# Two pairs of banks for the last early maxima, and the last key rows on ScalarE

## The diff under test

The last two units of the early maxima get different pairs of banks: the ninth (number 8) banks 5 and 6, the tenth banks 3 and 4. The ninth waits for ScalarE's last rows out of banks 5 and 6; the tenth waits, as the ninth did before, for eight reads. The second half of the last key rows is moved by ScalarE instead of VectorE. The two groups of zeros (2 and 5) ahead of the two units go, and two more (6 instead of 4) stand behind them.

```diff
--- before.py
+++ after.py
@@ -85,7 +85,7 @@
 
 
 BUSY_BEFORE_SCORES = 1, 4
-BUSY_BEFORE_TURN, BUSY_BEFORE_MAXIMA = (8, 4), (5, 4)
+BUSY_BEFORE_TURN, BUSY_BEFORE_MAXIMA = (8, 4), (5, 6)
 AT_QKV, AT_OUT, AT_EXPERTS, AT_LINEAR = range(4)
 
 
@@ -707,7 +707,8 @@
                 take_values(dve, i // HALF)
                 if layer:
                     t["first_maxima"].maximum(dve, 7)
-                leave_second(dve, i)
+                if layer == 0 or i < len(order) - 1:
+                    leave_second(dve, i)
         if layer:
             t["first_maxima"].maximum(dve, 8)
             t["first_maxima"].maximum(dve, 9)
@@ -935,6 +936,11 @@
                 leave_first(act, i)
         if layer == 0:
             sizes_of(act)
+        else:
+            act.wait_ge(selected, 2 * len(order))
+            last = len(order) - 1
+            nc.scalar.activation(rows_of(last, 1), psum[:, select_bank(last, 1):select_bank(last, 1) + 2, 0:width(last)],
+                                 ACT.Identity, bias=t["ones_column"][:]).then_inc(second_left, 1)
 
     def sizes_of(act):
 
@@ -1064,9 +1070,7 @@
             if layer and i == 2 * HALF:
                 t["first_maxima"].scores(pe, 5)
         if layer:
-            keep_busy(nc, t, 2, 2)
             t["first_maxima"].scores(pe, 8)
-            keep_busy(nc, t, 2, 5)
             t["first_maxima"].scores(pe, 9)
 
     return Project(Stage(sync, scalar, vector, gpsimd, tensor), ln, normalise, transpose, copy, product, round_high, lower, select,
@@ -1327,7 +1331,7 @@
     UNITS = [(0, 2, 512, 256, (0, 2)), (0, 3, 512, 512, (0, 1)), (0, 3, 512, 512, (1, 2)),
              (0, 1, 256, 256, (0, 2)), (2, 2, 256, 256, (0, 2)), (2, 3, 256, 256, (0, 2)),
              (0, 0, 0, 256, (0, 2)), (1, 1, 0, 256, (0, 2)), (1, 2, 0, 256, (0, 2)), (1, 3, 0, 256, (0, 2))]
-    BANK = 3
+    BANKS = [3] * 8 + [5, 3]
 
     def __init__(self, nc, sem, t):
         self.nc, self.t = nc, t
@@ -1340,7 +1344,11 @@
         needed = 2 if n < 3 else HALF + 2 if n < 6 else 2 * HALF + 2
         pe.wait_ge(t["first_left1"], needed)
         pe.wait_ge(t["second_left1"], needed)
-        if n:
+        if n == 8:
+            pe.wait_ge(t["first_left1"], 3 * HALF)
+        elif n == 9:
+            pe.wait_ge(self.read, 8)
+        elif n:
             pe.wait_ge(self.read, n)
         if n == 3:
             pe.wait_ge(t["low_done1"], HALF + 2)
@@ -1351,13 +1359,13 @@
                 skip = seen_by_all(1) * part
                 for half in range(2):
                     at = slice(ROWS * half, ROWS * half + ROWS)
-                    nc.tensor.matmul(t["psum"][:, self.BANK + half, 0:(a1 - a0) * keys].rearrange("p (a c) -> p a c", c=keys)[:, :, keys - width + skip:],
+                    nc.tensor.matmul(t["psum"][:, self.BANKS[n] + half, 0:(a1 - a0) * keys].rearrange("p (a c) -> p a c", c=keys)[:, :, keys - width + skip:],
                                      t["eyes"][at, part], t["later_keys"][1][at, part:part + 1, skip:].to_broadcast([ROWS, a1 - a0, width - skip]),
                                      start=part == 0, stop=False, skip_group_check=True)
         for a in range(a0, a1):
             for half in range(2):
                 at = slice(ROWS * half, ROWS * half + ROWS)
-                last = nc.tensor.matmul(t["psum"][:, self.BANK + half, (a - a0) * keys:(a - a0 + 1) * keys],
+                last = nc.tensor.matmul(t["psum"][:, self.BANKS[n] + half, (a - a0) * keys:(a - a0 + 1) * keys],
                                         t["qT"][1][at, 0, 0, a, j * P:(j + 1) * P].bitcast(F32R),
                                         t["kT"][at, 0, a, k0:k0 + keys].bitcast(F32R),
                                         start=not masked, stop=True, skip_group_check=True)
@@ -1369,7 +1377,7 @@
         which, j, _, keys, (a0, a1) = self.UNITS[n]
         dve.wait_ge(self.made, n + 1)
         dst = t["third_tops"][:, :, a0:a1, j] if which == 2 else t["tops"][:, 0, which, :, a0:a1, j]
-        self.nc.vector.reduce_max(dst, t["psum"][:, self.BANK:self.BANK + 2, 0:(a1 - a0) * keys].rearrange("p h (a q) -> p h a q", q=keys),
+        self.nc.vector.reduce_max(dst, t["psum"][:, self.BANKS[n]:self.BANKS[n] + 2, 0:(a1 - a0) * keys].rearrange("p h (a q) -> p h a q", q=keys),
                                   axis=AX_X).then_inc(self.read, 1)
 
 
```

## The program it belongs to

```python
x = L0_attn_x                                        # (4, 1024, 256), 16 heads of 16
x = x + layernorm(L0_attention(layernorm(x)))        # causal softmax
x = x + layernorm(L0_experts(layernorm(x)))          # 16 experts, 4 chosen per token
x = x + layernorm(L1_attention(layernorm(x)))        # below
x = x + layernorm(L1_linear(layernorm(x)))           # binarised weight

def L1_attention(h):
    q, k, v = split(h @ w_qkv + b_qkv)
    scores = einsum(q, k) / hd + slopes * (key - query)
    scores = where(key <= query, scores, lowest)
    return (softmax(scores) @ v) @ w_proj + b_proj
```

## Baseline

| what | value |
|---|---|
| median of 3 runs | 372.43 us |
| the profiled execution | 372.15 us, span 370.4 us on its slowest core |
| cores | 368.0 to 370.4 us, granted clock 0.993 to 0.997 |
| TensorE matmul | 344.5 us busy, 93% |
| VectorE | 250.0 us busy, 68% |
| ScalarE | 165.4 us busy, 45% |
| chain that ended last | PE 80%, DVE 9%, ACT 7%, issue 2% |
| zeros (line 482) on TensorE | 84 matmuls, 25.2 us |

### Profiler output for the unedited kernel

The page is one execution under the profiler, slowest core; times in us unless marked ns, Lnnn a source line. Parts: engine busy times, 40 slices in busy tenths (PEclk is TensorE's granted clock), DMA queues, the critical chain, the costliest instruction groups (busy, mean ns, idle before and its releaser), DMA issues.

```text
span 370.4 us, 6709 instructions; the slowest of 8 cores (368.0 to 370.4 us)
## 1 busy us (share of the span) xinstructions
PE 344.5 (93%) x2701; PEld 198.6 (54%) x2701; DVE 250.0 (68%) x434; ACT 165.4 (45%) x236; POOL 62.4 (17%) x110
## 2 busy tenths in 40 slices
PE   8999998989899899999999999999999899998974
PEld 3464544544334343346788886668665344444652
DVE  3477599889788988315755963364767888886242
ACT  1345403565665657995110122321242267668522
POOL 8213760041100203324002110000200000000032
PEclk9999999999999999999999999999999999999988
DMA  6326000010000640200996482000002000000001
GB/s 162 107 45 194 1 2 5 2 29 16 15 14 4 161 113 20 61 15 24 223 245 162 114 247 65 0 2 0 2 0 58 2 2 4 4 0 4 2 0 57
DMA packets 19100, 20.23 MB, mean 55 GB/s; under 512 B 4429, under 2 KB 14733, under 8 KB 19070
## 3 DMA queue, kind: packets, MB, share of 16 engines
q1 hardware_dynamic: 17726, 18.20, 18.8%
q0 software_dynamic: 1344, 1.61, 1.6%
HBM read 17.39 MB, written 0.64 MB: 49 GB/s over the span
## 4 chain that ended last, share of the span: by engine, by line
PE 80%; DVE 9%; ACT 7%; issue 2%; POOL 1%; DMA 1%; POOLq 0%; SPq 0%; DVEq 0%; ACTq 0%
PE psum L1223 14%; PE psum L1769 11%; PE psum L1210 8%; ACT prob L1249 6%; PE psum L981 6%; PE psum L1183 6%; PE psum L1145 5%; PE psum L1781 5%; DVE tops L1272 5%; PE psum L998 5%; PE psum L1030 4%; PE psum L482 4%; PE psum L1546 4%; PE psum L1916 1%; PE psum L1155 1%
## 5 line engine op out<-in xcount | busy, mean ns | idle before, releaser
L1249 ACT ACTIVATE prob<-psum 128x1024 f32<-128x1024 f32 (+3 forms) x128 | 110.2, 894 | 72.2 <-PE psum L1210 70.6
L1272 DVE TENSOR_REDUCE tops<-psum 128x2 f32<-128x1024 f32 (+3 forms) x110 | 121.5, 1144 | 16.4 <-PE psum L1183 15.9
L1223 PE MATMUL psum<-prob,val 128*32 128x512 f32 (+7 forms) x640 | 61.6, 465 | 1.0 <-ACT prob L1249 0.9
L1210 PE MATMUL psum<-qT,kT 64*128 64x512 f32 (+7 forms) x320 | 55.8, 389 | 2.5 <-DVE tops L1272 1.5
L1183 PE MATMUL psum<-kT,qT 64*128 64x512 f32 (+3 forms) x264 | 50.0, 403 | 1.1 <-ACT prob L1249 1.1
L523 POOL TENSOR_SCALAR shifted<-moments 128x2 f32<-128x2 f32 (+1 forms) x18 | 4.0, 221 | 191.4 <-DVE moments L505 98.1
L1210 PEld LDWEIGHTS psum<-qT,kT 64*128 64x128 f32 x320 | 28.1, 189 | 12.7 <-DVE tops L1272 7.1
L1667 ACT ACTIVATE prob<-psum 128x256 f32<-128x256 f32 x22 | 8.5, 385 | 57.8 <-PE psum L1769 57.8
L1312 POOL DMA_DIRECT2D norm<-heads x32 | 15.8, 501 | 87.4 <-ACT heads L1258 87.2
L981 PE MATMUL psum<-normT,w_qkv 128*128 128x512 f32 (+2 forms) x80 | 28.1, 480 | 1.4 <-ACT normT L886 0.7
L1183 PEld LDWEIGHTS psum<-kT,qT 64*128 64x128 f32 x264 | 23.3, 187 | 11.2 <-ACT prob L1249 5.4
(11 more groups left out here) (139 smaller groups left out, 424.2 us busy)
## 6 DMA issues: line engine op xcount, KB each, us to landing
prob<-in_w_in SPq DMA_DIRECT2D x14, 256.0 KB, 4.9
prob<-in_w_down SPq DMA_DIRECT2D x14, 128.0 KB, 5.1
w_qkv<-in_w_in SPq DMA_DIRECT2D x6, 256.0 KB, 4.2
norm<-heads POOLq DMA_DIRECT2D x32, 32.0 KB, 1.8
scratch<-in_w_down SPq DMA_DIRECT2D x8, 128.0 KB, 4.2
w_qkv<-in_w_qkv SPq DMA_DIRECT2D x1, 768.0 KB
x<-in_x SPq DMA_DIRECT2D x2, 256.0 KB, 2.9
w_qkv<-in_w_qkv SPq DMA_DIRECT2D x4, 128.0 KB, 5.9
```

What stands on the lines that cost most here:

```text
L1210: last = nc.tensor.matmul(psum[:, slot_bank(s) + half, (a - a0) * (q1 - q0):(a - a0 + 1) * (q1 - q0)], kT[halves[half], g, a, kb * P:(kb + ...
L1223: last = nc.tensor.matmul(accs[h * VW:(h + 1) * VW, k % 2, q0 - qc * C:C], val[:, g, kb, h * VW:(h + 1) * VW], prob[:, v % PROBS, h // 2, ...
L1249: nc.scalar.activation(prob[:, v % PROBS, a0:a0 + per, :, 0:q1 - q0].rearrange("p a h q -> p h a q"), psum[:, slot_bank(s):slot_bank(s) + ...
L1272: nc.vector.reduce_max(tops[:, k, 0 if masked else 1, :, a0:a0 + per, j], psum[:, slot_bank(s):slot_bank(s) + 2, 0:per * keys] .rearrange( ...
```

## On the chip

New time over old: 0.9959, so close to no change.

| | before | after |
|---|---|---|
| median | 372.43 us | 370.94 us |
| lowest to highest of 5 runs | 372.24 to 372.55 us | 370.70 to 370.99 us |
| slowest core of the profiled execution | 370.4 us | 369.1 us |

The ratio is 0.9959 with a 95% interval of 0.9944 to 0.9973: 1.5 us, or 0.41%, faster. In two of the eight executions with the last key rows back on VectorE, one of the kernel before beside them, and nearly all of the last two experiments, some cores ran at a mean granted clock of 0.86 to 0.98 and took 372 to 408 us; the ratios leave such executions out, and the last two experiments are read by their undisturbed cores alone.

What follows compares the result with a forecast made beforehand. The prediction took a serial hand-over, not throughput, to bound the kernel where the change acts; 0.35 + 0.66 = about 1.0 us off 372.4 gave 371.4 us, range 370.8 to 372.2.

Steps and rivals of the forecast that it cites:

- The serial hand-over: Between last layer 1 values and first turned maxima, VectorE's key rows and two reductions sharing one bank pair run in series.
- 0.35 us for the reduction of the ninth maximum: Key rows off VectorE and two zeros gone: ninth reduction starts at about 283.45 instead of 283.80.
- 0.66 more for the tenth: Tenth scores go to the free bank pair: last reduction follows directly, at about 284.7 instead of 285.71.
- The zeros behind the scores cost nothing: Zeros moved behind the last scores end near 285.3, before the maximum ends near 285.9, at no cost.
- the idle pieces are too short to lose the clock: Before the transpose, TensorE's idle pieces grow to about 0.6 from 0.44 us; clock thought to stay 1.00.
- strongest way to the other side: Fewer zeros, clock falls to 1.2 GHz as attention starts: 3.0 us more, about 374.4 us; slower given 0.05.
- Attention shifts as a whole: Everything from the transpose on moves earlier by about 1.0 us: 372.4 - 1.0 = 371.4 us.

Runs made afterwards that it cites:

- the last two experiments: The change with four instead of six zeros behind the tenth unit (undisturbed mean 368.73 us), and with nine instead of four zeros before the transpose (369.63 us).

## Afterwards

### Why the prediction was right, and where one term was short

**The serial hand-over was the limit: right.** The forecast was that the last two early maxima waited on each other through one pair of PSUM banks, with VectorE's key rows ahead of them. The time from the first matmul of the last values to the transpose of the maxima, the interval, fell from 8.85 to 7.76 us on every core. The main cause is the second pair of banks: with one pair again, ScalarE's help and the moved zeros kept, the two last reductions stood 1.92 us apart, the interval was 8.84 us on five cores, and the kernel took 372.97 us against 372.53 for the kernel before beside it (ratio 1.0020, 1.0006 to 1.0035). It was slower because on the three other cores the clock fell to 1.2 GHz near 285 us, which made their interval 9.95 to 10.36 us. The Trainium skill, "PSUM — Partial Sum Buffer", section "PSUM bank collisions raise a hardware error", wants a bank guarded between its writer and its reader; by that, the wait for the read could not just be dropped. No run here dropped it. The trace agrees as far as different banks go: after the change TensorE wrote the tenth unit's scores until 283.21 us while VectorE read the ninth's from 282.94.

**0.35 us for the reduction of the ninth maximum and 0.66 more for the tenth: right in sum, 1.0 against 1.09 us measured.** The ninth starts 0.31 us earlier, the tenth 1.09. Most of the 0.09 us too little is the step between the two: the forecast put the second about 1.25 us behind the first, as one is recorded as 1.23 us long, and measured it starts 1.14 us behind. For the ninth the forecast named the key rows on VectorE as the limit. The chain of waits before the change shows another that ended at the same moment, two zeros ahead of its scores:

```profile
282.73 0.54 PE psum L482 x2
283.26 0.52 PE psum L1360 x4
```

So the parts overlap. With the key rows back on VectorE the interval was 7.94 us, so moving them was worth 0.18 us. With the two and five zeros back ahead of the ninth and tenth scores it was 8.49 us: the two hold the ninth reduction back by 0.24 us, the five (1.25 us) the tenth scores, and together they cost 0.73 us. The banks, the zeros and the key rows each lift one of three limits that lay close together, and the banks and the key rows bring little without the zeros moved: 372.23 us, ratio 0.9997 (0.9984 to 1.0010). No run had the two pairs of banks alone or the moved zeros alone.

**The zeros behind the scores cost nothing: right; the idle pieces are too short to lose the clock: right only with those zeros in place.** With the change the longest idle piece of TensorE ahead of the transpose is 0.83 us (the forecast said about 0.6, from 0.44 before) and the granted clock stays 1.00 there on all eight cores. With none of the six zeros the scores and reductions kept their times, but TensorE idled 2.45 us, the clock fell to 1.2 GHz on all eight cores near 285 us, and the kernel took 373.35 us, 2.4 us more than with the change and more than before it. So the forecast's strongest way to the other side, a clock that falls as attention starts, was a real one, kept off by the zeros. Its price of 3.0 us was too high for one core, where the mean span rose by 1.4 us, and near the 2.4 us of the slowest. With four instead of six zeros TensorE idled 1.26 us and no undisturbed core fell. The Trainium skill, "TensorE: Matmul & The Clock Gate", section "Part 1: The HAM clock gate", has the clock follow how busy TensorE has lately been; the trace agrees, 1.23 us busy of 3.90 ahead of the fall.

**Attention shifts as a whole, so 372.4 - 1.0 = 371.4 us: right in direction and range, short by 0.5 us in size.** The kernel took 370.94 us, near the lower end of the range. Of the 0.5 us, 0.09 is the interval. Attention did shift as a whole: from its first exponential to its last group of weighted sums it took 52.96 to 53.05 us on fifteen of the sixteen cores of the two traces. The step that was mis-sized is taking the shift of one core for that of the slowest of eight. The mean span of the cores fell by 1.12 us (369.69 to 368.57), the slowest of eight by 1.58 (370.66 to 369.08 on average). As far as the two traces show, the difference lies mostly in the last stages, where the clock falls after TensorE has waited. By core, in us, with the arrival at the last values and the tail from the start of the last group of weighted sums of attention to the end of the span:

| core | arrival before | tail before | arrival after | tail after |
|---|---|---|---|---|
| 0 | 278.45 | 23.69 | 278.46 | 24.53 |
| 1 | 277.78 | 23.13 | 279.36 | 23.54 |
| 2 | 279.08 | 24.14 | 279.29 | 23.61 |
| 3 | 279.19 | 24.06 | 277.99 | 23.89 |
| 4 | 279.04 | 23.77 | 278.77 | 24.15 |
| 5 | 278.07 | 23.13 | 279.07 | 23.88 |
| 6 | 278.60 | 23.83 | 278.64 | 24.48 |
| 7 | 278.95 | 23.13 | 279.34 | 23.61 |

Before, the three cores that arrived after 279.0 had long tails (23.77 to 24.14, mean of all 23.61), so lateness added up. After, the four late ones have 23.54 to 23.88 and the early ones 23.89 to 24.53: the tails level the cores out, though the mean tail is no shorter (23.96 us; these two executions differ by only 0.65 us in the mean span).

The reason can be read from the clock records of the two traces. A late core is one whose clock first rose late: the arrival is 275.7 to 275.9 us plus half of the time of that rise (3.9 to 7.3 us, where the spacing of the zeros at the start goes from 0.43 to 0.21 us) on all sixteen cores. On the eleven cores that fell at 356.0 to 358.5 us, in either kernel, the fall stands 351.6 us behind the same rise. So the fall moves with the core's clock and not with the work, and against the work it comes later on a late core. Counted from the start of the last group of weighted sums it came after 11.4 to 12.1 us before the change and after 12.0 to 13.2 us with it. Both traces lie roughly on one curve: the tail grows from 23.69 us at 11.4 to 24.53 at 12.5, and is down to 23.61 at 13.2. Before the change the late cores stood nearer to the worst place than the early ones; with it they are past it. Busy times and granted clock by stretch, of a late core of before (core 3):

```profile
354.00:358.40 4.40, 2.14 (x12) 1.05 (x11) 1.68 (x8) 1.09 (x5) 1.85 (x4) 1.00 0.00 0
358.40:361.80 3.40, 3.40 (x10) 2.43 (x9) 2.10 (x8) 0.99 (x4) 0.93 (x2) 0.50 0.00 0
361.80:366.00 4.20, 3.15 (x16) 2.11 (x15) 0.88 (x2) 1.97 (x8) 1.10 (x3) 1.00 0.07 28
```

and of a late core after (core 7):

```profile
354.00:358.00 4.00, 1.72 (x9) 0.83 (x8) 1.63 (x5) 0.90 (x4) 1.85 (x4) 1.00 0.00 0
358.00:362.00 4.00, 3.31 (x17) 2.21 (x16) 1.95 (x7) 1.65 (x6) 2.05 (x4) 1.00 0.00 0
362.00:366.00 4.00, 1.48 (x8) 0.87 (x6) 1.39 (x4) 0.95 (x4) 0.93 (x2) 0.95 0.17 66
```

The first ran its last stage from 358.4 to 361.8 at 1.2 GHz with TensorE never idle; the second had the full clock to 365.6. The fall comes at about the same time after arrival in both kernels (358.4 on the core that arrived at 279.19 before, 358.5 on the one of 279.29 after), while the work now stands 1.1 us earlier against it, and on two late cores of after it doesn't come there at all (nor on cores 1, 5 and 7 of before). By the Trainium skill, "TensorE: Matmul & The Clock Gate", section "Part 1: The HAM clock gate", the phase in which the chip looks at activity is not set by the start of a kernel; the trace agrees as far as it shows falls that do not move with the work. A second source is core 7 of the kernel before, which fell in attention and took 54.10 us for a stretch that the others do in 53.0:

```profile
294.00:296.50 2.50, 1.81 (x22) 1.02 (x26) 1.90 (x2) 1.30 (x3) 0.00 (x0) 1.00 0.00 0
296.50:299.90 3.40, 3.40 (x18) 0.97 (x18) 1.65 (x2) 1.58 (x2) 0.00 (x0) 0.50 0.00 0
299.90:302.00 2.10, 1.97 (x22) 0.97 (x24) 2.10 (x3) 1.62 (x3) 0.00 (x0) 0.99 0.04 8
```

No core of after fell there in its trace. With the change and a plain delay of 1.1 us, by five more zeros ahead of the transpose, the undisturbed cores had about the mean (369.63 against 369.44 us) and the spread of before again (nine in ten of them at most 1.0 us above the mean, against 1.3 before and 0.4 with the change). So the narrower spread comes from the earlier start of the work, and not from a busier TensorE. That the falls are what carries it is read from single cores and was not tested by itself, and how much each of the two sources adds to the 0.46 us between mean and slowest stays open.

### What to carry to other kernels

When a producer and a consumer hand one buffer to and fro at the end of a serial stretch, price every limit that ends near the same moment (buffer, filler work in the producer's order, the consumer's other duties): here the gain without the second pair of banks was nothing, without the moved zeros 0.36 and without ScalarE's help 0.91 of the 1.09 us. Filler matmuls belong behind the work that someone waits for, not between, and should not simply be deleted: where they stood costs 0.7 us, and having none behind the last scores costs 2.4 (1.4 in the mean of the cores). Where the metric is the slowest of several cores, give the forecast a term for the spread of the cores in the stages behind the change, since a shift common to all cores can widen or narrow it.

### What was not expected

- Without the zeros between the scores and with one pair of banks, the clock fell on three of eight cores at 284.4 to 286.1 us, and the time from the last values to the transpose was 9.95 to 10.36 us there instead of 8.84.
- One core in eight fell at 294.7 to 296.5 us in the traces of four kernels that start attention at different times (before, key rows on VectorE, zeros between, and no zeros behind, there for the second time), for 3.4 us each, and lost 1.0 to 1.6 us of a 53.0 us stretch. On core 7 of the kernel before, TensorE was busy 1.81 of 2.50 us ahead of it.
- On VectorE a reduction can start before the operation ahead of it ends in the records: key rows at 281.82 for 0.74 us, the next reduction at 282.48 on core 3 with the key rows on VectorE.
